# Expert rows scattered with their routing data, and the combine done inside the expert pass

## Chip, cores and metric

One Trainium2 chip; the program runs on 8 cores, each on its own 4096 tokens with its own copies of all weights. No data pass between cores. The metric is the time of the slowest core in device microseconds.

## What is computed

Post-norm attention over three neighbours, then a mixture of experts with 8 experts, 2 per token. The reference, cut to what matters:

```python
# x: (4, 8192, 1024), 16 heads of 64
xp = x @ Wp.T + bp
q = (xp @ Wq.T + bq) / 8; k = xp @ Wk.T + bk; v = xp @ Wv.T + bv
idx = [(i - 1) % s, i, (i + 1) % s]
attn = softmax(einsum('bshd,bsnhd->bshn', q, k[:, idx]))
x = layernorm(x + einsum('bshn,bsnhd->bshd', attn, v[:, idx]) @ Wo.T + bo)

p = sigmoid(x @ router_w.T)                  # 8 experts
top_w, sel = top_k(p, 2); top_w /= top_w.sum() + 1e-20
y_e = square(relu(x @ W1_e)) @ W2_e          # W1_e, W2_e: 1024 x 1024
out = layernorm(x + sum over the two chosen e of top_w * y_e)
```

## The kernel before

Each core goes through five stages, which follow each other.

**Fusing weights.** Wp is folded into Wq, Wk and Wv: `pe_fuse` (L516) runs 16 groups of 8 matmuls for each of the three (L527), and ACT evicts them to `cq`, `ck`, `cv` (L793). POOL loads the f32 weights with a cast to bf16 (`wp_sb`, `wx`, `wo`; L401 to L413), each as one transfer. Bias rows are computed along the way (`pe_bias_row` L506, L545) and split by DVE into two bf16 parts in `brow` (`dve_bias_row` L865). The columns of q, k and v are permuted on the host, so that heads are the innermost index.

**Attention.** 32 tiles of 128 tokens, in a loop over `a` whose parts are written out for each engine in order. PE transposes x (`pe_x`), projects k, v, q (`pe_p` L569, bias by a matmul with `sel2`, L580), transposes the mixed values (`pe_m_tr`), applies wo (`pe_wo`), transposes the normalized row (`pe_r_tr`) and computes router logits (`pe_r_mm`). ACT evicts. DVE multiplies q with three k tiles (L910), sums over the 64 of each head (`L915`, a view with the head as the outer index of a head-innermost tensor), does the softmax, the weighted sum (L938 to L947) and, with `r = po + x` (L962, once per tile), the statistics of the norm. ACT writes the normalized tile `r1n` in bf16 (L773).

Meanwhile POOL converts w1 and w2 to bf16 in DRAM, in 64 transfers of 1 MB of f32 (`convert` L336), and loads x two tiles at a time (`x_load` L347, L351).

For each group of four tiles DVE finds the two experts of each token (`dve_top2` L981), PE ranks tokens within an expert (`pe_rank`), and DVE turns that into slots (`dve_slots` L1008). POOL then scatters the token's number to a table in DRAM, `tokt`, by slot: eight indirect transfers per group, each of 128 entries of two bf16, 4 bytes (`scatter` L354, L358). SP stores `r1n` to `r1n_hbm` (L474), four tiles at a time.

**Table.** `dve_table` (L1022) computes which expert each of the 72 tiles (three lanes of 24) belongs to. SP reads the token table back (L479), PE picks from it (L720) and DVE makes the row indices `xidx_u` (L1079).

**Experts.** 72 tiles of up to 128 rows in the order of `tile_order` (L35), which deals tiles from three lanes; a lane keeps its w1 and w2 in SBUF. Per tile POOL gathers the rows of x from `r1n_hbm` (`x_gather` L364, four buffers) and the lane's next weights (`w_gather` L373; indices out of range, which move nothing, when the expert stays the same). PE transposes (L652), multiplies with w1 (L665), transposes a (L676), multiplies with w2 (L688). ACT applies relu (L858), copies aT (L830) and evicts y (L837); DVE copies xgT (L1096) and squares (L1105). SP stores y, 512 KB of f32, to `yslot` (L485).

**Combine.** 32 tiles of tokens: POOL gathers both y rows of each token (`y_gather` L387, L391), SP loads the residual row `rg` (L490), DVE adds with the two gates (L1139, L1141) and takes statistics, ACT normalizes (L849), SP stores two tiles at a time (L499).

POOL issues its transfers in program order; a wait there holds all that is behind it. The same holds for SP.

Of the kernel before, what the change touches and what calls it, by code (L numbers as in the profile page):

```python
# [23 lines left out]
NL = 3  # L24
LANE = 24
NS = NL * LANE
SKIP = 65536.0

# [3 lines left out]
RN = 8  # L32


def tile_order():  # L35
    left = [LANE] * NL
    order = []
    for lane in [0, 0, 0, 1] + [2, 1, 0] * NS:
        if left[lane]:
            order.append((lane, LANE - left[lane]))  # L40
            left[lane] -= 1
    return order


def build_program(T):
# [12 lines left out]
    bpw_h = din("bpw", [128, NCH * 64])  # L58
# [5 lines left out]
    cb_h = din("cb16", [128, 4 * 128 + 2 * NT])  # L64
    NCF = 8 + 8 + 8 + 32 + NS + 1 + 1 + 16
# [12 lines left out]
    out_pj = out_h.rearrange("(p j) d -> p j d", j=NT)  # L78
# [54 lines left out]
    brow = sb("brow_sb", [64, 3 * 1024], BF16)  # L133
# [24 lines left out]
    r1n = sb("r1n", [128, RN * 1024], BF16)  # L158
# [18 lines left out]
    sb = sbufs(pm)  # L177
    for i in range(1, NL):
        w1s.append(sb(f"w1_l{i}", [128, NCH * 1024], BF16))
        w2s.append(sb(f"w2_l{i}", [128, NCH * 1024], BF16))  # L180
    xg = sb("xg", [128, 4 * 1024], BF16)
# [4 lines left out]
    ysb = sb("ysb", [128, 3 * 1024], F32)  # L186
    n_e = sb("n_e", [128, 8], F32)
    tb1 = sb("tb1", [128, NS * 8], F32)
    tb2 = sb("tb2", [128, NS * 8], F32)
    tl_e = sb("tl_e", [128, 8], F32)  # L190
    ct_e = sb("ct_e", [128, 8], F32)
    on_e = sb("on_e", [128, 8], F32)
    bp_e = sb("bp_e", [128, 8], F32)
    el = sb("el", [128, 2], F32)
    bs_e = sb("bs_e", [128, 8], F32)
    rb = sb("rb", [128, 16], F32)
    rn = sb("rn", [128, 16], F32)
    rv = sb("rv", [128, 12], F32)
    pick = sb("pick", [128, 2 * NS], BF16)
# [1051 lines left out]
```

## Time and profile before

| | us |
|---|---|
| time, median of 3 | 1927.28 (1915.47 to 1931.46) |
| profiled execution, span of the slowest core | 1932.2 |
| spans of all cores | 1901.7 to 1932.2 |
| PE busy | 1337.5, 69% |
| DVE busy | 780.1, 40% |
| ACT busy | 604.8, 31% |
| POOL busy | 412.6, 21% |
| q0, POOL's transfers: packets' time as a share of 16 engines | 54.7%, 143.55 MB |
| q1, SP's transfers | 12.5%, 75.87 MB |

Times in the rows below count from the start of the span. In a timeline a row is: start, duration, engine, line, operation, output and inputs, shapes, count, and in brackets the idle time of the engine before it with what ended it ("issue" is a time in which no wait is seen).

### The profile page before, as it was taken

The numbers are of one execution on the slowest core, as the hardware profiler recorded it, in microseconds if no ns is written. First come the engines' busy times: TensorE is split into PE (matmuls) and PEld (weight loads), VectorE is DVE, ScalarE is ACT, GpSimd is POOL, SyncE is SP. The second block draws the span as 40 slices with busy tenths as digits, with TensorE's granted clock in tenths as the row PEclk, the third lists the DMA queues.
The fourth block names the chain that finished last, engine by engine and source line by source line (L and its number), as shares of the span: only waits on it lengthen the run. The fifth ranks groups of instructions, "written<-read, shape, count | busy, mean of one in ns | idle before, by whom it ended". The sixth has DMA issues, their size and how long they took to land.

```text
span 1932.2 us, 22738 instructions; the slowest of 8 cores (1901.7 to 1932.2 us)
## 1 busy us (share of the span) xinstructions
PE 1337.5 (69%) x7385; PEld 624.3 (32%) x7385; DVE 780.1 (40%) x1281; ACT 604.8 (31%) x1003; POOL 412.6 (21%) x438
## 2 busy tenths in 40 slices
PE   3988999387595875949672019999999999970000
PEld 1443444133242332414230004554555555530000
DVE  0112887266273644827381102111111111117776
ACT  1222444043141322314131003443444444433333
POOL 1100011102011020201002023333333333324332
PEclk9999999698697887969885559999999999995555
DMA  9599195999959899792204162735373345339997
GB/s 154 81 126 165 27 113 67 9 88 39 57 72 17 99 20 80 52 33 42 20 4 11 11 198 83 256 116 185 99 262 110 127 169 190 99 114 298 308 312 262
DMA packets 82957, 220.86 MB, mean 114 GB/s; under 512 B 26518, under 2 KB 27286, under 8 KB 77212
## 3 DMA queue, kind: packets, MB, share of 16 engines
q0 software_dynamic: 63392, 143.55, 54.7%
q1 hardware_dynamic: 19452, 75.87, 12.5%
q8 instruction: 63, 1.03, 0.3%
q14 instruction: 50, 0.41, 0.1%
HBM read 473.73 MB, written 96.63 MB: 295 GB/s over the span
## 4 chain that ended last, share of the span: by engine, by line
PE 52%; DMA 12%; another core or an unknown queue 12%; DVE 11%; issue 5%; ACT 4%; DVEq 3%; POOL 1%; ACTq 1%; SPq 0%; POOLq 0%
PE ps_o L688 12%; PE ps_j L665 11%; PE ps_j L583 11%; PE ps_o L606 4%; DMA rg<-r1n_hbm 4%; DVE scores L915 3%; PE ps_j L527 3%; DMA xg<-r1n_hbm,xidx_u 2%; DMA tokt<-cb_sb,slot_u 2%; PE ps_o L527 2%; PE ps_ta L652 2%; DMA wx<-wqt 2%; PE ps_tb L676 1%; PE ps_j L580 1%
## 5 line engine op out<-in xcount | busy, mean ns | idle before, releaser
L665 PE MATMUL ps_j<-w_l,xgT 128*128 128x512 bf16 x1152 | 264.2, 383 | 20.1 <-DMA w_l<-w1b,widx_u 20.1
L688 PE MATMUL ps_o<-w_l,aT 128*128 128x512 bf16 x1152 | 262.1, 381 | 2.1 <-ACT aT L830 1.6
L1105 DVE TENSOR_TENSOR a_sb<-hr 128x512 bf16<-128x512 bf16 x144 | 61.3, 426 | 478.1 <-ACT hr L858 478.1
L915 DVE TENSOR_REDUCE scores<-prod 128x48 f32<-128x3072 bf16 x32 | 182.2, 5695 | 2.9
L858 ACT ACTIVATE hr<-ps_j 128x512 bf16<-128x512 f32 x144 | 86.0, 597 | 240.8 <-PE ps_j L665 240.8
L665 PEld LDWEIGHTS ps_j<-w_l,xgT 128*128 128x128 bf16 x1152 | 110.6, 99 | 142.1 <-issue 25.4
L583 PE MATMUL ps_j<-cv,xT 128*128 128x512 bf16 x544 | 129.7, 391 | 32.0 <-ACT k_r L753 26.4
L688 PEld LDWEIGHTS ps_o<-w_l,aT 128*128 128x128 bf16 x1152 | 110.1, 98 | 122.8 <-issue 4.6
L837 ACT COPY ysb<-ps_o 128x512 f32<-128x512 f32 x144 | 84.4, 586 | 200.0 <-PE ps_o L688 200.0
L583 PE MATMUL ps_j<-cq,xT 128*128 128x512 bf16 x512 | 143.0, 430 | 0.0
L910 DVE TENSOR_TENSOR prod<-q_r,k_r 128x3072 bf16<-128x3072 bf16 (+2 forms) x42 | 56.9, 1376 | 205.4 <-ACT v_r L753 183.1
L358 POOL DMA_INDIRECT tokt<-cb_sb,slot_u x64 | 69.5, 1087 | 319.8 <-DVE slot_u L1019 304.4
L583 PE MATMUL ps_j<-ck,xT 128*128 128x512 bf16 x544 | 136.3, 395 | 0.3 <-issue 0.3
L606 PE MATMUL ps_o<-wo,mixT 128*128 128x512 bf16 x512 | 135.6, 412 | 0.0
L382 POOL DMA_INDIRECT w_l<-w2b,widx_u x72 | 71.1, 987 | 214.1 <-PE ps_o L688 203.2
L382 POOL DMA_INDIRECT w_l<-w1b,widx_u x72 | 71.2, 990 | 144.5 <-PE ps_j L665 132.0
L391 POOL DMA_INDIRECT yg<-yslot,yslot_u x64 | 66.2, 1034 | 127.2 <-DVE r L1141 100.8
L368 POOL DMA_INDIRECT xg<-r1n_hbm,xidx_u x72 | 73.6, 1023 | 75.1 <-DVE xidx_u L1079 55.9
L618 PE MATMUL ps_ta<-cb_sb,r1n 128*128 128x128 bf16 x256 | 23.2, 244 | 93.9 <-ACT r1n L773 75.3
L583 PEld LDWEIGHTS ps_j<-cv,xT 128*128 128x128 bf16 x544 | 53.8, 100 | 101.3 <-issue 40.9
L753 ACT CAST k_r<-ps_j 128x512 bf16<-128x512 f32 x68 | 39.7, 587 | 142.0 <-PE ps_j L583 84.1
L527 PE MATMUL ps_j<-wx,wp_sb 128*128 128x512 bf16 x240 | 57.3, 397 | 33.8 <-DMA wx<-wqt 33.8
(166 smaller groups left out, 1613.4 us busy)
## 6 DMA issues: line engine op xcount, KB each, us to landing
yslot<-ysb SPq DMA_DIRECT2D x72, 512.0 KB, 3.0
w1b<-w POOLq DMA_DIRECT2D x32, 512.0 KB, 13.8
w2b<-w POOLq DMA_DIRECT2D x32, 512.0 KB, 55.4
out<-ot SPq DMA_DIRECT2D x16, 1024.0 KB, 9.8
x_r<-xs POOLq DMA_DIRECT2D x16, 512.0 KB, 33.4
r1n_hbm<-r1n SPq DMA_DIRECT2D x8, 1024.0 KB, 30.3
rg<-r1n_hbm SPq DMA_DIRECT2D x32, 256.0 KB, 11.7
wp_sb<-wp POOLq DMA_DIRECT2D x1, 2048.0 KB, 19.0
```

The lines of the kernel that those rows point to most:

```text
L358: g.indirect_dma_start(out=tokt[:, :], out_offset=bass.IndirectOffsetOnAxis(ap=su[:, k * NT + j:k * NT + j + 1], axis=0), in_=cb[:, 512 + ...
L368: g.indirect_dma_start(out=c1024(xg, s % 4), out_offset=None, in_=r1n_hbm[:, :], in_offset=bass.IndirectOffsetOnAxis(ap=xi_u[:, t:t + 1], ...
L382: g.indirect_dma_start(out=dst[lane][:, :], out_offset=None, in_=src[:, :], in_offset=bass.IndirectOffsetOnAxis(ap=wi_u[:, t:t + 1], axis= ...
L391: g.indirect_dma_start(out=c1024(yg, (j % CR) * 2 + k), out_offset=None, in_=yslot[:, :], in_offset=bass.IndirectOffsetOnAxis(ap=yu[:, k * ...
L527: mm = pe.matmul(fbank(n), wp_sb[:, kc * 1024 + dc * 128:kc * 1024 + dc * 128 + 128], w[:, kc * 1024 + jg * 512:kc * 1024 + jg * 512 + 512 ...
L583: mm = pe.matmul(bank, xt[:, kc * 128:(kc + 1) * 128], PROJ[w][:, kc * 1024 + hf * 512:kc * 1024 + hf * 512 + 512], start=(kc == 0 and w = ...
L606: mm = pe.matmul(c512(po, hf), mt[:, kc * 128:(kc + 1) * 128], wo[:, kc * 1024 + hf * 512:kc * 1024 + hf * 512 + 512], start=False, stop=( ...
L665: mm = pe.matmul(pj[n % 3], xt[:, kc * 128:(kc + 1) * 128], w1s[lane][:, kc * 1024 + hf * 512:kc * 1024 + hf * 512 + 512], start=(kc == 0) ...
L688: mm = pe.matmul(c512(po, hf), at_[:, kc * 128:(kc + 1) * 128], w2s[lane][:, kc * 1024 + hf * 512:kc * 1024 + hf * 512 + 512], start=(kc = ...
L837: a_.copy(c512(c1024(ysb, s % 3), hf), c512(po, hf)).then_inc(y_ev, 1)
L858: a_.activation(c512(hr, n % 4), pj[n % 3], AF.Relu).then_inc(h_rl, 1)
L915: v.tensor_reduce(s48.rearrange("p (n h) -> p n h", h=NH), prod.rearrange("p (n d h) -> p n h d", n=3, h=NH), op=ALU.add, axis=AX.X)
```

## The change

The program is rewritten around one idea for the second half, with three smaller edits before it.

- Rows of `r1n` become 1088 bf16 wide (2176 bytes): 1024 values, then, as f32, the one-hot of each of the two experts with a tile count, two gates and the token's number. The scatter sends whole rows in expert order to `xsd` in DRAM, once for each of the two experts. `r1n` gets 12 buffers for 8. The table, its clearing, its read-back and the matmuls on it go, and so do the stores to `r1n_hbm`; the x gather now reads `xsd` at positions known without a table, and brings the routing data along.
- 71 tiles in lanes of 26, 23 and 22, sorted by a key. Each tile finds from its routing data (`dve_roles`, three tiles at a time) whether it is the first or the second visit of a token. ACT scales y by the gate while evicting it. A first visit scatters its y row to `acc` in DRAM, a second visit gathers that row, adds it and the residual (the x row, still in SBUF), normalizes and scatters the finished row to the output. Rows of the other kind have an index out of range and move nothing. The combine stage goes.
- wp, wqt, wkt, wvt and wot come as 40 f32 chunks of 512 KB from SP's queue through six buffers, cast by DVE. wp and wqt alternate; the first five groups of the first fusion run over the chunks as they land.
- q and k keep their natural order of columns (head outermost), so L915 sums over contiguous elements. Bias rows of q and k lie in one tensor, at partitions 0, 32 and 64, 96; the bias matmul contracts over 128 rows. In the loop `pe_wo` comes ahead of `pe_r_mm`, and 8 conversions are issued ahead of the loop, then 2 per iteration.

```diff
-LANE = 24
-NS = NL * LANE
+LANES = (26, 23, 22)
+KEY0 = (0, 10, 14)
+XG = 9   # x rows; also YR = 3, OR = 3, SG = 6, RN = 12
 def scatter(g, grp):
     g.wait_ge(d_sl, grp + 1)
...
             g.indirect_dma_start(
-                out=tokt[:, :],
-                out_offset=bass.IndirectOffsetOnAxis(ap=su[:, k * NT + j:k * NT + j + 1], axis=0),
-                in_=cb[:, 512 + 2 * j:514 + 2 * j], in_offset=None,
+                out=xsd[:, :],
+                out_offset=bass.IndirectOffsetOnAxis(ap=su[:, c0:c0 + 1], axis=0),
+                in_=r1f[:, s0:s0 + RW32].bitcast(U32), in_offset=None,
...
+def a_scatter(g, s):
+    g.wait_ge(y_ev, 2 * s + 2)
+    g.indirect_dma_start(out=acc[:, :], ... ia_u, s ... in_=c1024(ysb, s % YR) ...).then_inc(st_a[s % YR], 16)
+def a_gather(g, s):
+    g.wait_ge(d_role, s // 3 + 1)
+    if s >= YR:
+        g.wait_ge(n_y, s - YR + 1)
+    if s >= 1:
+        g.wait_ge(st_a[(s - 1) % YR], 16 * ((s - 1) // YR + 1))
+    g.indirect_dma_start(out=c1024(ya, s % YR) ..., in_=acc[:, :], ... io_u, s ...).then_inc(ld_a[s % YR], 16)
+def o_scatter(g, s):
+    g.wait_ge(n_o, s + 1)
+    g.indirect_dma_start(out=out_h[:, :], ... io_u, s ... in_=c1024(ot, s % OR) ...).then_inc(st_o[s % OR], 16)
...
 # POOL, the expert loop
 for s in range(NS):
-    lane, i = order[s]
-    if i + 1 < LANE:
-        w_gather(g, lane, i + 1, False)
-    if s >= 1:
-        lane, i = order[s - 1]
-        if i + 1 < LANE:
-            w_gather(g, lane, i + 1, True)
-    if s + 3 < NS:
-        x_gather(g, s + 3)
+    if s >= 1:
+        a_scatter(g, s - 1)
+    if XG - 1 <= s + 7 < NS:
+        x_gather(g, s + 7)
+    if s + 1 < NS:
+        w_next(g, s + 1, False)
+    a_gather(g, s)
+    if s >= 2:
+        o_scatter(g, s - 2)
+    w_next(g, s, True)
...
+def stage(sp, i):
+    if i >= SG:
+        sp.wait_ge(d_cast, i - SG + 1)
+    src, _, kc = chunk(i)
+    sp.dma_start(out=c1024(stg, i % SG), in_=wview(src)[:, kc, :]).then_inc(ld_s[i % SG], 16)
...
 def pe_fuse(pe):
+    for kc in range(NCH):
+        pe.wait_ge(d_cast, 2 * kc + 2)
+        for n in range(5):
+            mm = pe.matmul(fbank(n), wp_sb[...], wx[0][...], start=(kc == 0), stop=(kc == NCH - 1))
...
-        v.tensor_reduce(s48.rearrange("p (n h) -> p n h", h=NH),
-                        prod.rearrange("p (n d h) -> p n h d", n=3, h=NH), op=ALU.add, axis=AX.X)
+        v.tensor_reduce(s48, prod.rearrange("p (m d) -> p m d", d=DH), op=ALU.add, axis=AX.X)
...
+def dve_final(v, s):
+    r = c1024(r2, s % 2)
+    v.wait_ge(y_ev, 2 * s + 2)
+    v.wait_ge(ld_a[s % YR], 16 * (s // YR + 1))
+    if s >= 2:
+        v.wait_ge(n_o, s - 1)
+    v.tensor_tensor(r, c1024(ysb, s % YR), c1024(ya, s % YR), ALU.add)
+    v.drain()
+    v.tensor_tensor(r, r, xgrow(s), ALU.add).then_inc(n_y, 1)
+    v.drain()
+    dve_stats(v, r, ...).then_inc(n_ln, 1)
...
 # DVE, the expert loop
-for s in range(NS):
+for s in range(NS + 1):
     if s + 1 < NS:
         dve_sq(v, s + 1)
     if s + 2 < NS:
         dve_xg(v, s + 2)
+    if s >= 1:
+        dve_final(v, s - 1)
+    if (s + 2) % 3 == 0 and s + 2 < NS:
+        dve_roles(v, (s + 2) // 3)
...
 # ACT, the expert loop: aT(s), relu(s + 1), then
+    if s >= 2:
+        act_out(a_, s - 2)
+    if s < NS:
+        act_y(a_, s)
```

## Rows read from the trace of the kernel before

**Rows 1.** First line of the profile page.
```profile
span 1932.2 us, 22738 instructions; the slowest of 8 cores (1901.7 to 1932.2 us)
```

**Rows 2.** Engine time by stage: stretch, length, five engines, clock, DMA share, GB/s.
```profile
0.00:157.00 157.00, 107.40 (x529) 48.54 (x529) 22.30 (x40) 30.95 (x50) 17.89 (x30) 0.97 0.87 120
157.00:1027.00 870.00, 658.26 (x3372) 282.69 (x3371) 500.92 (x759) 271.23 (x459) 104.71 (x121) 0.86 0.78 54
1027.00:1159.00 132.00, 10.32 (x70) 5.70 (x70) 16.67 (x72) 5.36 (x9) 18.95 (x19) 0.54 0.43 81
1159.00:1728.00 569.00, 561.54 (x3416) 287.33 (x3416) 104.94 (x218) 234.68 (x357) 204.84 (x205) 0.99 0.45 150
1728.00:1932.00 204.00, 0.00 (x0) 0.00 (x0) 135.31 (x192) 62.55 (x129) 66.21 (x64) 0.51 0.89 291
1400.00:1600.00 200.00, 199.33 (x1226) 102.50 (x1225) 36.33 (x75) 84.45 (x128) 76.17 (x77) 1.00 0.48 164
```

**Rows 3.** Timeline of PE, 30 to 160 us.
```profile
33.79 8.21 PE L527 MATMUL ps_j<-wx,wp_sb 128*128 128x512 bf16 x24 [33.79 <-DMA wx<-wqt]
...
64.38 1.91 PE L511 MATMUL ps_r<-wx,bpw_sb 128*64 128x512 bf16 x8
...
135.47 1.74 PE L538 MATMUL ps_r<-bpw_sb,wx 128*128 128x1 bf16 x64
...
156.87 0.60 PE L580 MATMUL ps_j<-brow_sb,cb_sb 64*128 64x512 bf16 x1
```

**Rows 4.** Timeline of DVE, L962 alone: first, two neighbours, last of 32.
```profile
213.18 1.23 DVE L962 TENSOR_TENSOR r<-ps_o,x_r 128x1024 f32<-128x1024 f32 x1
...
268.43 1.22 DVE L962 TENSOR_TENSOR r<-ps_o,x_r 128x1024 f32<-128x1024 f32 x1
...
287.04 1.22 DVE L962 TENSOR_TENSOR r<-ps_o,x_r 128x1024 f32<-128x1024 f32 x1
...
1027.31 1.23 DVE L962 TENSOR_TENSOR r<-ps_o,x_r 128x1024 f32<-128x1024 f32 x1 [11.37 <-PE ps_o L606]
```

**Rows 5.** Engine time in two stretches of 10 us, columns as in rows 2.
```profile
350.00:360.00 10.00, 0.27 (x1) 0.00 (x0) 0.00 (x0) 0.00 (x0) 0.00 (x0) 0.51 2.40 7
410.00:420.00 10.00, 9.46 (x61) 4.50 (x59) 6.04 (x5) 6.47 (x11) 0.68 (x1) 1.00 1.00 171
```

**Rows 6.** Timelines of POOL and SP: the last table scatter, the table's read-back.
```profile
1065.92 0.98 POOL L358 DMA_INDIRECT tokt<-cb_sb,slot_u  x1 [0.27 <-issue]
...
1118.23 0.79 SPq L479 DMA_DIRECT2D tabs<-tokt  x2
```

**Rows 7.** Timelines of ACT, POOL and PE, 1030 to 1166 us.
```profile
1043.28 0.20 ACT L765 ACTIVATE mv<-mv 128x1 f32<-128x1 f32 x1 [12.28 <-issue]
...
1057.18 0.98 POOL L358 DMA_INDIRECT tokt<-cb_sb,slot_u  x1 [30.47 <-DVE slot_u L1019]
...
1159.01 5.38 PE L665 MATMUL ps_j<-w_l,xgT 128*128 128x512 bf16 x16 [20.15 <-DMA w_l<-w1b,widx_u]
```

**Rows 8.** Timeline of POOL: scatters of one group, and a gather.
```profile
336.29 2.26 POOL L358 DMA_INDIRECT tokt<-cb_sb,slot_u  x1 [0.27 <-issue]
...
340.06 0.97 POOL L358 DMA_INDIRECT tokt<-cb_sb,slot_u  x1 [0.27 <-issue]
...
1225.59 1.02 POOL L368 DMA_INDIRECT xg<-r1n_hbm,xidx_u  x1 [0.27 <-issue]
```

**Rows 9.** DMA issues: tensors, queue, count, KB each, median us to landing.
```profile
yslot<-ysb SPq DMA_DIRECT2D x72, 512.0 KB, 3.0
...
xg<-r1n_hbm,xidx_u POOLq DMA_INDIRECT x72, 4.1
```

**Rows 10.** Groups of instructions by line and form: busy us, mean ns, idle before.
```profile
L915 DVE TENSOR_REDUCE scores<-prod 128x48 f32<-128x3072 bf16 x32 | 182.2, 5695 | 2.9
...
L1139 DVE SCALAR_TENSOR_TENSOR r<-yg,gts,rg 128x1024 f32<-128x1024 f32 x32 | 41.4, 1294 | 60.3 <-DMA rg<-r1n_hbm 38.4 <-DMA yg<-yslot,yslot_u 20.4
```

More of the change, by code:

```diff
@@ L23 @@
 CAP = 4096
-NL = 3
-LANE = 24
-NS = NL * LANE
+EROWS = E * CAP
 SKIP = 65536.0
+ROW = 1088
+RW32 = ROW // 2
+M_OH = 512
+M_G = 530
+M_TOK = 532
+LANES = (26, 23, 22)
+NL = len(LANES)
+NS = sum(LANES)
+START = tuple(sum(LANES[:i]) for i in range(NL))
+KEY0 = (0, 10, 14)
 KR = 6
@@ L31, with key_of @@
 XP = 4
-RN = 8
-def tile_order():
[L36 to L42, printed above, removed]
+RN = 12
+SG = 6
+XG = 9
+YR = 3
+OR = 3
+CF_EOFF = 0
+CF_E = 8
+CF_8ME = 16
+CF_128M = 24
+CF_T = 56
+CF_TP = CF_T + NS
+CF_KEY = CF_TP + NS
+CF_TOK = CF_KEY + NS
+CF_P = CF_TOK + NT
+NCF = CF_P + 1
+def key_of(lane, i):
+    return 3 * i + KEY0[lane]
+def tile_order():
+    return sorted(((lane, i) for lane in range(NL) for i in range(LANES[lane])),
+                  key=lambda t: key_of(*t))
 def build_program(T):
@@ L230, in build_program @@
     b_ev = sem("b_ev")
-    b_z = sem("b_z")
     x_tr = sem("x_tr")
@@ L417, in gpsimd_program @@
         c = 0
-        g.wait_ge(st_z, 16)
+        for _ in range(8):
+            convert(g, c)
+            c += 1
         for a in range(NA + 4):
@@ L421, in gpsimd_program @@
                 x_load(g, (a + 3) // 2)
-            for _ in range(3 if a < 8 else 2):
+            for _ in range(2):
                 if c < NCV:
@@ new lines, in gpsimd_program @@
+            if XG - 1 <= s + 7 < NS:
[6 more added lines that the diff above has]
+            w_next(g, s, True)
+        o_scatter(g, NS - 2)
+        o_scatter(g, NS - 1)
+    def sync_program(sp):
+        for i in range(16):
+            stage(sp, i)
+            if i == 3:
+                sp.dma_start(out=cf, in_=cf_h).then_inc(b_ld, 16)
+                sp.dma_start(out=bvs, in_=bv_h).then_inc(b_ld, 16)
+                for row, base, cols in ((0, 0, 0), (1, 64, 0), (2, 0, 1024)):
+                    for q in (base, base + 32):
+                        sp.dma_start(out=brf[q:q + 1, cols:cols + 1024],
+                                     in_=brow_h[row:row + 1, :]).then_inc(b_ld, 16)
+        for i in range(16, 40):
+            stage(sp, i)
+        sp.wait_ge(d_z, 1)
+        sp.dma_start(out=xsd[EROWS:EROWS + 1, :], in_=zrow.bitcast(U32)).then_inc(st_z, 16)
@@ L1020, in dve_slots @@
[L1020 to L1027 removed]
+        v.tensor_copy(pos2[:, 0:32], pr[:, 64:96])
+        if grp == NG - 1:
+            v.tensor_copy(n_e[:, 0:8], pr[:, 96:104])
+        v.tensor_tensor(ge8(pos2[:, 32:64], 4), ge8(pr[:, 64:96], 4), per_e(c_eoff, 4),
+                        ALU.add).then_inc(d_ps, 1)
@@ L1066, in dve_table @@
-        v.tensor_scalar(bt, e_t, 128.0, c_p, ALU.mult, ALU.add)
-        v.drain()
-        for i in range(1, NL):
-            v.memset(same[:, i * LANE:i * LANE + 1], 0.0)
+        for i in range(NL):
+            v.memset(same[:, START[i]:START[i] + 1], 0.0)
         v.drain()
@@ L1124, in vector_program @@
         dve_sq(v, 0)
-        for s in range(NS):
+        dve_roles(v, 0)
+        for s in range(NS + 1):
             if s + 1 < NS:
```

860 lines of the change are left out of this document (462 added, 398 removed).

## The prediction

> **What bounds the kernel now.** The span of the profiled execution is 1932.2 us [rows 1]; the median of the runs shown is 1927.28, so I sum against the span and take 5 us off at the end. The first view to read is the table of engine time by stage [rows 2]; it shows that the stages have different limits. In the expert stage (1159 to 1728) PE is busy 561.54 of 569.00 us at clock 0.99: PE sets it. In the last stage (1728 to 1932) PE does nothing and the DMA engines are 0.89 busy at 291 GB/s: the combine is traffic. The stage 1027 to 1159 has 10.32 us of PE in 132. In the attention stage (157 to 1027) no engine is full, PE 658 and DVE 501 of 870, while the DMA share is 0.78 at only 54 GB/s.
>
> So the second view is the pace of the attention loop, one L962 per iteration [rows 4]. The first is at 213.18, the last, the 32nd, at 1027.31: 814.1 us over 31 intervals, 26.3 each. Yet 268.43 to 287.04 is 18.6. The third view, engine time in two stretches of 10 us [rows 5], shows the difference. At 410 PE works 9.46 of 10 us although the DMA share is 1.00 at 171 GB/s; at 350 every engine has stopped, with 7 GB/s moved. (A share above 1 comes of long packets, counted where they start.) A full queue of large transfers doesn't stop the loop; something else does, and it came some 10 us after eight table scatters of 128 entries of 4 bytes [rows 8]. The end of the loop shows the same alone: the last of the scatters is issued at 1065.92 and SP, which waits for them, goes on at 1118.23 [rows 6]: 52.3 us for 1024 entries of 4 bytes, 0.051 us each. I read it as the narrow writes blocking the memory for everything else, the fetch of instructions too: ACT stood 12.28 us between two instructions without a wait [rows 7].
>
> The Trainium skill, "DMA: Bandwidth & Descriptors", section Specifications, says that below 512 bytes a transfer becomes a read-modify-write. By that rule rows of 2176 bytes cost their bytes and no more; the trace shows the narrow half alone, so the other half is a rival below.
>
> **The change, stage by stage.**
>
> *Start.* PE begins at 33.79, when all of wp and wqt (8 MB of f32) has landed; 16 groups last to 64.38, 1.9 us each [rows 3]. After, they come as sixteen f32 chunks in pairs, and five groups accumulate as pairs land. 8 MB at the 291 GB/s of the combine [rows 2] are 28.8 us; as before they end at 34. I take 30, 1 us for the last pair's matmuls and 11 groups of 1.9: 52, 12 earlier. From 64.38 to 135.47 two more fusions follow, unchanged [rows 3]; their chunks come while PE works. Forty casts on DVE cost at most 1.29 us each, what an f32 pass over 1024 with two inputs takes [rows 10]: 52 us, of which 24 lie before PE's second fusion and arrive faster than one per 1.5 us. DVE is busy 22 of 157 us there [rows 2]. From 135.47 to 156.87 lie 21.4 us of bias rows and first transposes [rows 3]. The transposes now lie earlier, beside evictions; the 32 bias matmuls (7.6 us at the groups' 0.24) and a DVE round trip of about 3 move behind the first k and v: 10 saved. Together 22 (bounds 10 and 28). If a late chunk holds DVE, its bias rows stop PE's: that is the lower bound.
>
> *Attention.* The 64 narrow scatters, the table's clearing and the eight stores of r1n go; 64 scatters of 128 rows of 2176 bytes come, 2.2 MB a group, 13 us of DMA at 171 GB/s [rows 5] out of a group's 74. They are issued as the old ones, at 0.97 + 0.27 us [rows 8]; queued behind them on POOL are x loads and conversions, with two loads of reserve. L915 takes 5695 ns over a strided view [rows 10]; contiguous I bound it by 5.7 and, at 1.26 ns an element as L1139 runs 1024 in 1294 ns, 3.9. I take 3.9: 1.8 us of DVE an iteration. In the 18.6 us intervals PE is the limit, so this is worth 0 there; it buys room for the wider routing work. If DVE were the limit it would be worth at most 31 x 1.8 = 56. The bias matmul contracts over 128 rows for 64 with the same columns: 0. Moving wo ahead of the router's matmuls leaves PE's sum alone. So 31 x 18.6 = 577 in place of 814: 237 saved, with 19.8 an iteration as the worse bound (614) for routing groups that disturb the loop. First L962 at 213 - 22 = 191, last at 768.
>
> *Between loop and experts.* From the last L962 to the last group's first scatter are 1057.18 - 1027.31 = 29.9 us, of which 12.28 the stall [rows 7]: 17.6, and 3 for more slot instructions. Eight issues end 10 us later [rows 6 and 8]. Landing: 4.1 as for an x gather [rows 9], bounds 3.0 and 8.3; not 52. Reading the token table back, four matmuls and the copies go. Then a gather (4.1), a transpose and copy (2), and the second gather behind 2 MB of w2 (7 us at 291 GB/s): PE starts experts at about 768 + 48 = 816. Before, the steady pace starts at 1159.01, after 20.15 us for the second load of w1 [rows 7]; now the first four tiles share a lane whose w1 is there.
>
> *Experts.* Before: 71 tiles from 1159 in 569 us. A steady tile is 48 PE instructions; 1226 in 200 us make 25.5 tiles, 7.83 each [rows 2]. Per tile after, from rows 2: PE 199.33 / 25.5 = 7.8. ACT 84.45 / 25.5 = 3.3 plus the combine's 62.55 / 32 = 2.0: 5.3. DVE 36.33 / 25.5 = 1.4 plus 135.31 / 32 = 4.2 plus a third of some 14 small role instructions, about 1.2 with their drains: 6.8 busy, near 7.5 with all drains. POOL had three indirect issues per tile and gets six: x gather, two weights, acc scatter, acc gather, out scatter, at 0.99 + 0.27 [rows 8]: 7.6. Bytes: 164 GB/s x 7.83 us = 1.28 MB a tile; off goes the 0.52 MB store, on come three passes of 4096 rows of 4 KB, 0.71 MB: share 0.48 to 0.56. Three engines now stand at 7.5 to 7.8, in queues that wait on each other. The tightest ring: POOL's gather of acc for tile s+1 waits until the scatter of tile s has landed, behind it on POOL are the out scatter, a weight gather and the next acc scatter. The ring lasts L + 3 x 1.26 = L + 3.8, where L is the landing of the scatter. No row shows a wide scatter; nearest are the gather of 256 KB, 4.1, and the store of 512 KB, 3.0 [rows 9]. L = 4.1 gives 7.9, just above PE. I take 8.1 a tile for the third tile's role work and 16 weight transfers which land ahead of a scatter. To the 569 (8.0 a tile with its own hiccups) I add 0.25 x 71 = 18 and 10 for the swaps: 597. End of PE: 1413.
>
> *Combine.* 204 us go [rows 2]. A tail stays: eviction, two adds, statistics (4.2), normalization (2.0), issue and landing (1.3 + 4): 13, and 4 for the cold clock at the first tiles. Sum: 816 + 597 + 17 = 1430 of span, 1425 as a time; I say 1430.
>
> **The rivals.**
>
> *A. The sum above*: three engines side by side, 8.0 to 8.6 a tile, 1370 to 1475.
>
> *B. POOL becomes the limit by waiting for DVE.* In rows 8 one scatter took 2.26 us instead of 0.97; DVE was in a bf16 product of two SBUF tensors. After, DVE has per tile two f32 adds (1.29 each) and two squares, 3.4 of 7.8 us: 44% of the six issues meet one and lose on average half of 1.29. 6 x 0.44 x 0.65 = 1.7, so 9.3 a tile: 660 in place of 597, 1490. Against it: L1139 has two SBUF tensors too, and gathers beside it kept to about 1.03. The Trainium skill, "SBUF — State Buffer", section "Who interferes with whom", says that a Vector instruction with two SBUF inputs contends with a GpSimd instruction that reads SBUF. By that rule B is the forecast; the trace agrees with it in the product and not in L1139.
>
> *C. A scattered row costs by the row.* At 0.051 us a write, whatever its width, the loop keeps its 26.3 (+237), the end keeps its 52, and in the experts an acc scatter lands 128 x 0.051 = 6.5 later: L = 10.6, ring 14.4, 71 x 14.4 = 1022 for 597. 1430 + 237 + 48 + 425 = 2140, slower. It decides from L = 11.5 on with a fast loop: 71 x 15.3 = 1086, then 1920. For it: the only scatter to memory in the trace behaves so. Against: 128 rows of 4 KB, in order, land in 3.0 [rows 9].
>
> *D. The stalls are of the conversions, not of the table.* 32 MB still pass through the queue in the loop; then 237 stay: 1667. Against: rows 5 at 410, PE busy at a full queue.
>
> **How the numbers follow.** A 0.62, B 0.25, D 0.09, C 0.04. The likeliest gives 1430. The range 1370 to 1560 takes A whole and most of B, and leaves about 0.2 out (D, C, a worse B). A measurement here can tell about 1% from no change. A, B and D are faster: 0.96; C is slower, 0.03, or by a milder price within 1%, 0.01.
>
> **What would show it.** Right: L962 every 18.6 us without a stretch of stopped engines; first expert matmul near 816; the transposes of a (L676) every 7.8 to 8.6; no stage after the experts. B shows as indirect issues of 1.5 us and more, C as scatters that land in 10 us, D as stopped stretches while only conversions run. The forecast is wrong most easily in L and in POOL's issue time: each 0.1 us a tile is 7 us.

## The result, and the profile after

The changed kernel takes 1539.67 us (median of 4 runs, 1530.7 to 1552.47) beside 1929.37 for the kernel before: a ratio of 0.798, 95% interval 0.790 to 0.806. The forecast was 1430. The profiled execution is the slowest of the four, with a span of 1550.7 us [rows 1 for before].

The first view is the span and clock of every core of the changed kernel.

```profile
core 0: 1465.5 us, clock 0.940
...
core 5: 1550.7 us, clock 0.930
...
die 0 (median of its cores): 1461.7 us, clock 0.939
die 1 (median of its cores): 1523.7 us, clock 0.933
```

Cores 4 to 7 are 62 us longer. In the kernels that keep all traffic to `acc`, the engines of one die's cores (4 to 7 on this chip, 0 to 3 on another) pause now and then in the expert stage: they stand without a wait whose end the profile can name. So the comparisons below go by a core of the other die, the quiet one, and by the slowest core only where the text says so.

The table of engine time by stage, core 0 of the changed kernel (stretch, length, five engines, clock, DMA share, GB/s), answers to [rows 2].

```profile
0.00:145.00 145.00, 111.54 (x530) 47.85 (x530) 43.21 (x74) 33.29 (x54) 14.27 (x25) 0.96 0.95 217
145.00:745.00 600.00, 558.89 (x3445) 279.89 (x3443) 450.52 (x865) 270.56 (x461) 112.20 (x127) 0.97 0.50 87
745.00:812.00 67.00, 27.91 (x141) 13.36 (x142) 15.35 (x37) 8.79 (x13) 25.08 (x25) 0.65 0.63 214
812.00:1450.00 638.00, 564.95 (x3268) 281.18 (x3266) 421.46 (x942) 358.16 (x619) 436.52 (x401) 0.95 0.47 151
```

Attention is now PE's: 559 of 600 us. In the expert stage PE has 565 of 638. POOL's issues take 437, 6.2 a tile; with the gap of some 0.3 us before each of six, which the forecast's 7.6 a tile counts too, that is by estimate 8.0 of the 9.0 us of a tile. POOL is about as full as forecast.

Three summaries by line on core 0 (count: shortest, median, longest in ns, first and last start in us): the residual add, one per iteration [rows 4], the eviction of the transposed `a`, one per expert tile, and the store to `acc`.

```profile
L1062 DVE TENSOR_TENSOR r<-ps_o,x_r x32: 1215/1219/1226, 200.4 to 719.1; 128x1024 f32<-128x1024 f32 x32
...
L887 ACT COPY aT<-ps_tb x71: 1002/1006/1012, 770.6 to 1442.5; 128x1024 bf16<-128x1024 bf16 x71
...
L432 POOL DMA_INDIRECT acc<-ysb,ia_u x70: 972/1012/2057, 804.9 to 1443.5; - x70
```

PE's first expert matmul starts at 762.4 and its last at 1447.0. Against the forecast's sum core 0 has: first add 200.4 for 191 (+9); loop 518.7 for 577 (-58); loop to first expert matmul 43 for 48 (-5); experts 685 for 597 (+88); tail 18 for 17 (+1). That makes 1430 + 35 = 1465. On core 5 the terms are 208.2 (+17), 534.3 (-43), 46 (-2), 744 (+147) and 18 (+1): 1550. So the loop came out faster than forecast and the experts slower, on the slowest core by 147 us.

Where the experts lose time on core 0 is seen in the waits of 812 to 1400 (engine, line, who ended the wait: total us, times, longest).

```profile
DVE r L1271 <- DMA ya<-acc,io_u: 143.7, 45, 9.4
...
PE ps_tb L753 <- DVE a_sb L1263: 65.9, 22, 8.2
POOL ya L443 <- DMA acc<-ysb,ia_u: 59.9, 18, 6.7
```

And one slow tile there, in the timeline (start, duration, engine, instruction, idle before and its releaser):

```profile
881.65 1.21 POOL L416 DMA_INDIRECT w_l<-w1b,widx_u  x1 [0.30 <-issue]
883.29 0.99 POOL L443 DMA_INDIRECT ya<-acc,io_u  x1 [0.43 <-issue]
...
887.22 1.00 POOL L432 DMA_INDIRECT acc<-ysb,ia_u  x1 [0.31 <-issue]
...
892.83 1.23 DVE L1271 TENSOR_TENSOR r<-ysb,ya 128x1024 f32<-128x1024 f32 x1 [8.48 <-DMA ya<-acc,io_u]
...
895.18 1.03 POOL L443 DMA_INDIRECT ya<-acc,io_u  x1 [4.31 <-DMA acc<-ysb,ia_u]
...
901.30 1.01 PE L753 MATMUL ps_tb<-cb_sb,a_sb 128*128 128x128 bf16 x8 [7.15 <-DVE a_sb L1263]
```

A weight gather goes out at 881.65. The gather from `acc` of 883.29 is behind it in the same queue and lands 9.5 us later, at 892.83. DVE stands 8.48 us at the late add, the squares of the next tile stand behind the add, and PE waits 7.15 for them. Meanwhile the store of 887.22 lets POOL go on at 895.18, after holding it for 4.31.

Such a wait also costs afterwards. PE's granted clock is 0.50, the lower of its two levels, from 898 to 902, and the 16 matmuls that start at 902.11 take 4.54 us where 3.62 is usual.

### The profile page after: what moved, and what is told of

Its sections match the earlier page's. It is cut to its first block, busy times and chain, and to the rows that moved or that the text cites. A ratio compares the mean times of both kernels' runs of the same rounds, so it can differ in the third digit from the quotient of the medians.

```text
span 1550.7 us, 24693 instructions; the slowest of 8 cores (1448.3 to 1550.7 us)
## 1 busy us (share of the span) xinstructions
PE 1283.8 (83%) x7381; PEld 623.5 (40%) x7381; DVE 935.3 (60%) x1922; ACT 668.1 (43%) x1154; POOL 591.0 (38%) x578
## 4 chain that ended last, share of the span: by engine, by line
PE 61%; another core or an unknown queue 10%; DVE 7%; issue 7%; DMA 6%; ACT 4%; DVEq 3%; ACTq 1%; POOL 0%; POOLq 0%; SPq 0%
PE ps_j L655 19%; PE ps_j L742 13%; PE ps_o L765 11%; PE ps_o L680 6%; PE ps_j L580 2%; DMA stg<-wot 2%; DMA stg<-wqt 2%; PE ps_j L652 2%; PE ps_tb L753 1%; DMA w_l<-w1b,widx_u 1%; PE ps_o L580 1%; DVE scores L1016 1%; ACT hr L881 1%; ACTq L834 1%
## 5 line engine op out<-in xcount | busy, mean ns | idle before, releaser
L742 PE MATMUL ps_j<-w_l,xgT 128*128 128x512 bf16 x1136 | 279.0, 401 | 45.3 <-DVE xgT L1254 20.7
L896 ACT ACTIVATE ysb<-ps_o,gsel 128x512 f32<-128x512 f32 x142 | 93.8, 680 | 156.0 <-remote 114.9
L390 POOL DMA_INDIRECT xsd<-r1n,slot_u x64 | 72.9, 1138 | 220.8 <-DVE r1n L1134 205.4
L655 PE MATMUL ps_j<-cq,xT 128*128 128x512 bf16 x512 | 120.9, 379 | 0.0
L1016 DVE TENSOR_REDUCE scores<-prod 128x48 f32<-128x3072 bf16 x32 | 107.3, 3353 | 2.9
L443 POOL DMA_INDIRECT ya<-acc,io_u x71 | 80.9, 1139 | 69.9 <-DMA acc<-ysb,ia_u 42.4
L1011 DVE TENSOR_TENSOR prod<-q_r,k_r 128x3072 bf16<-128x3072 bf16 (+2 forms) x42 | 56.9, 1375 | 77.2 <-ACT v_r L825 76.6
L1271 DVE TENSOR_TENSOR r<-ysb,ya 128x1024 f32<-128x1024 f32 x71 | 86.4, 1217 | 19.4 <-issue 11.1
L450 POOL DMA_INDIRECT out<-ot,io_u x71 | 78.3, 1103 | 36.9 <-ACT ot L906 18.1
L811 ACT COPY xT<-ps_ta 128x1024 bf16<-128x1024 bf16 x34 | 34.4, 1012 | 133.1 <-PE ps_ta L639 86.4
L906 ACT ACTIVATE ot<-r,mv 128x1024 f32<-128x1024 f32 x71 | 88.2, 1242 | 5.3 <-issue 0.5
```

What stands on the lines that cost most here:

```text
L443: g.indirect_dma_start(out=c1024(ya, s % YR).bitcast(U32), out_offset=None, in_=acc[:, :], in_offset=bass.IndirectOffsetOnAxis(ap=role_col ...
L450: g.indirect_dma_start(out=out_h[:, :], out_offset=bass.IndirectOffsetOnAxis(ap=role_col(io_u, s), axis=0), in_=c1024(ot, s % OR), in_offs ...
L655: mm = pe.matmul(bank, xt[:, kc * 128:(kc + 1) * 128], PROJ[w][:, kc * 1024 + hf * 512:kc * 1024 + hf * 512 + 512], start=(kc == 0 and w = ...
L742: mm = pe.matmul(pj[n % 3], xt[:, kc * 128:(kc + 1) * 128], w1s[lane][:, kc * 1024 + hf * 512:kc * 1024 + hf * 512 + 512], start=(kc == 0) ...
L896: a_.activation(c512(c1024(ysb, s % YR), hf), c512(po, hf), AF.Copy, scale=role_col(gsel, s)).then_inc(y_ev, 1)
L906: a_.activation(c1024(ot, s % OR), c1024(r2, s % 2), AF.Identity, bias=v[:, 5:6], scale=v[:, 4:5]).then_inc(n_o, 1)
```

## The experiments

Steps are means over the 70 intervals between the 71 copies of `aT`, the first interval included.

**e1_slack: the final add one tile later.**
```diff
-            if s >= 1:
-                dve_final(v, s - 1)
+            if s >= 2:
+                dve_final(v, s - 2)
...
-                act_out(a_, s - 2)
+                act_out(a_, s - 3)
```


> Only the order is changed: the final adds of a tile (L1271), its normalisation and its output scatter come one tile later, with one more ysb buffer and one row gather less ahead; all traffic stays. Theory 1 (the second visit's data, store to acc, landing, gather from acc, queue behind the 2 MB weight loads, and the late add holds DVE's squares of the next tile): the 15 to 16 us tiles at weight changes on cores 0 to 3 shrink, the 70 tile steps there go from 9.4-9.6 us to 8.0-8.5, some 70 to 110 us off those cores' spans. Theory 2 (POOL held by DVE's two-input adds, rival B): the instructions are the same, so 9.4-9.6 stays. Theory 3 (on cores 4 to 7 the scattered writes stop whole engines): cores 4 to 7 keep steps of 9.5 or more and the slowest core stays near 1500; without theory 3 they fall to the level of cores 0 to 3.

A miss: cores 0 to 3 step at 9.27 to 9.40 us, and DVE still waits for the landing. The summary of the copy on core 0:

```profile
L889 ACT COPY aT<-ps_tb x71: 1002/1005/1014, 796.6 to 1454.6; 128x1024 bf16<-128x1024 bf16 x71
```

A later reader alone hardly helps: the mean of cores 0 to 3 is 9.34, for 9.45 in the changed kernel. POOL's own order is unchanged: its gather still waits for the store just issued (63.1 us in 17 waits), and everything queued behind that gather on POOL comes late, weights among it (PE waits 46.7 us for w1 in 10 waits).

**e2_order: lane 0's skipped gather ahead of the first weights of lanes 1 and 2.**
```diff
-        w_gather(g, 1, 0, False)
-        w_gather(g, 1, 0, True)
...
+        w_next(g, 0, False)
+        w_gather(g, 1, 0, False)
+        w_gather(g, 1, 0, True)
...
-        w_next(g, 0, False)
```


> Only the order of POOL's first gathers is changed: the gather that is skipped for lane 0's second tile goes ahead of the first weights of lanes 1 and 2 (8 MB). If the 18.6 us wait for w_l before the second tile is that place in the queue, the step from the first to the second tile falls from 27-33 us to 8-14 on every core and each span by 15 to 22 us. If it is the bandwidth of the first loads (all 12 MB must land in any order), the wait moves to tiles 4 and 5 and the spans stay within 5 us.

The wait moved by one tile, sooner than the second theory put it. The changed kernel on core 0 (timeline of PE), and below it this one:

```profile
792.63 6.33 PE L742 MATMUL ps_j<-w_l,xgT 128*128 128x512 bf16 x16 [22.15 <-DMA w_l<-w1b,widx_u]
```
```profile
792.25 3.61 PE L742 MATMUL ps_j<-w_l,xgT 128*128 128x512 bf16 x16 [1.04 <-DMA w_l<-w1b,widx_u]
819.97 5.75 PE L742 MATMUL ps_j<-w_l,xgT 128*128 128x512 bf16 x16 [19.76 <-DMA w_l<-w1b,widx_u]
```

The second tile waits 1.04 us instead of 22.15, and the third, whose skipped gather is now the first behind the 8 MB, waits 19.76. Nothing is gained: the first four steps take 54.6 to 56.9 us on cores 0 to 3, for 53.5 to 56.4 in the changed kernel. A gather that moves nothing still waits its turn in the queue.

**e3_noacc: no traffic to `acc`.**
```diff
-                a_scatter(g, s - 1)
...
-            a_gather(g, s)
...
-        v.wait_ge(ld_a[s % YR], 16 * (s // YR + 1))
```


> Left out: the stores to acc and the gathers from acc, so a token gets only its second visit's part (the adds still run, on zeros). Theory 1: with no second visit to wait for, cores 0 to 3 step at 7.8-8.2 us a tile, 95 to 120 us off their spans. Theory 2: POOL issues four instead of five or six scatters and gathers a tile, so it falls too, but the add still sits beside POOL and indirect issues of 1.1 us or more stay. Theory 3 by the stores to acc: the pauses of all engines on cores 4 to 7 go and those cores come to the level of cores 0 to 3, near 1370. Theory 3 by something else: cores 4 to 7 stay 40 us or more behind cores 0 to 3.

The summary of the copy of `aT` on core 0:

```profile
L882 ACT COPY aT<-ps_tb x71: 1002/1003/1012, 798.6 to 1369.9; 128x1024 bf16<-128x1024 bf16 x71
```

All eight cores step at 8.15 to 8.18, which is 7.8 after the first interval (33 us); the spans are 1363 to 1395 and no core pauses. DVE's two f32 adds are still there, beside four issues of POOL a tile. So the whole price above 7.8 comes with `acc`. How it is paid shows in the stretch from the fifth copy of `aT` to the last, 66 tiles, in the changed kernel and under it in this one (core 0, columns as above):

```profile
827.00:1442.00 615.00, 546.12 (x3159) 271.87 (x3157) 403.44 (x901) 343.74 (x595) 421.02 (x386) 0.94 0.48 152
```
```profile
856.00:1369.00 513.00, 509.77 (x3087) 264.36 (x3148) 399.17 (x901) 341.44 (x593) 282.91 (x254) 1.00 0.38 121
```

Of the 102 us PE stands 66 and is busy for 36 more: at a granted clock of 0.94 on the mean the same matmuls take longer than at 1.00.

**e4_noout: only the last tile's output rows are stored.**
```diff
-                o_scatter(g, s - 2)
...
-        o_scatter(g, NS - 2)
...
```


> Left out: the scatter of the output rows of all tiles but the last. Theory 1: cores 0 to 3 change by less than 30 us, as the ring of acc stays. Theory 2: POOL is 1.3 us a tile less busy and the steps fall to 8.3 or below. Theory 3 by the stores of out: the pauses on cores 4 to 7 go, those cores come within 15 us of cores 0 to 3; else they stay 40 us or more behind.

Cores 0 to 3 step at 8.50 to 8.75 and end 50 us earlier than the changed kernel's, more than theory 1 allowed; cores 4 to 7 stay 44 us or more behind. The output's stores too lie in the queue between the two halves of the ring, so this run doesn't tell the ring from POOL's time.

**e5_store: stores to `acc`, no gathers.**
```diff
-            a_gather(g, s)
...
-        v.wait_ge(ld_a[s % YR], 16 * (s // YR + 1))
```


> Left out: the gathers from acc, so a token gets only its second visit's part; the stores to acc stay, and ysb still waits for them. Without both, the step was 7.8 us on every core (e3_noacc). If the scattered stores themselves stop the engines, cores 4 to 7 keep pauses and steps of 9 us and more and lie 60 us or more above cores 0 to 3. If what costs is the way back (store, landing, gather, add), all cores step at 7.8 to 8.2 and the time is 1390 to 1420.

Between the two. Core 0 steps at 8.18, as without `acc`: stores for which only the reuse of their buffer waits cost the quiet die 0.02 us a tile. Core 5 steps at 8.71, and the slowest core ends 49 us after the slowest of the quiet die. The summary of the copy on core 0:

```profile
L886 ACT COPY aT<-ps_tb x71: 1002/1004/1012, 775.3 to 1347.6; 128x1024 bf16<-128x1024 bf16 x71
```

**e6_apart: the same traffic, no dependence.**
```diff
-            g.wait_ge(st_a[(s - 1) % YR], 16 * ((s - 1) // YR + 1))
...
-            out=c1024(ya, s % YR).bitcast(U32), out_offset=None, in_=acc[:, :],
+            out=c1024(ya, s % YR), out_offset=None, in_=xs[:, :],
```


> The gathers take rows of the same size and number from the input xs in place of acc, and so don't wait for the stores; a wrong row is added. All the traffic stays, the dependence goes. Theory 1 (waiting for the landing): cores 0 to 3 step at 7.8 to 8.3, 90 to 120 us below the changed kernel. If the traffic itself is the price (8 MB stored and 8 MB read beside the weights): cores 0 to 3 keep 9.2 to 9.6. The pauses on cores 4 to 7 go if they come from reading what has just been stored, and stay (steps above 9.5 there) if they come from the amount of scattered traffic.

The summary of the copy on core 0:

```profile
L885 ACT COPY aT<-ps_tb x71: 1002/1004/1012, 776.8 to 1382.2; 128x1024 bf16<-128x1024 bf16 x71
```

Core 0 steps at 8.65. With 9.60 on core 0 of the changed kernel, 8.18 with stores alone and 8.16 without `acc`, the 1.44 us a tile divide into 0.02 for the stores, 0.47 with the gathers and 0.95 for waiting until the store has landed: 66 of 100 us. Core 0 is the die's slowest; by the means of cores 0 to 3 (9.45, 8.66, 8.17, 8.15) the waiting is 0.80 of 1.30. The runs are of several chips, so a tenth either way says little. The 0.47 isn't traffic alone: DVE still waits 56.2 us for the gathers here, and POOL has its sixth issue back. On core 5 the steps are, from without `acc` to the changed kernel, 8.17, 8.71, 10.02 and 10.46: there the traffic is most of it.

**e7_rows64: the bias matmuls over 64 rows again.**
```diff
-                pe.matmul(bank, selq if w == 2 else selk, brow[:, hf * 512:hf * 512 + 512],
+                b0 = 0 if w == 2 else 64
+                pe.matmul(bank, (selq if w == 2 else selk)[b0:b0 + 64, :],
+                          brow[b0:b0 + 64, hf * 512:hf * 512 + 512], start=True, stop=False)
...
```


> Only the bias matmuls of q, k and wo are changed back to a contraction over 64 rows (six an iteration). In the kernel before, one with the 8 matmuls behind it took 2.16 us against 1.94 after. If that is what made the undisturbed iteration 18.6 us before, it goes here from 16.65 to 17.9-18.1 and the attention loop gets 37 to 45 us longer. If the order of wo and the router, or DVE's shorter sum of scores, made it, the iteration stays at 16.6 to 16.8.

The median iteration of core 0 goes from 16.64 to 18.03 us, its loop from 518.7 to 550.9 (the residual add's summary):

```profile
L1063 DVE TENSOR_TENSOR r<-ps_o,x_r x32: 1216/1218/1225, 207.2 to 758.1; 128x1024 f32<-128x1024 f32 x32
```

The timeline of PE shows it in one pair. The changed kernel on core 0, and under it the kernel before on core 0:

```profile
305.93 0.38 PE L652 MATMUL ps_j<-brow_sb,cb_sb 128*128 128x512 bf16 x1
306.14 1.89 PE L655 MATMUL ps_j<-cq,xT 128*128 128x512 bf16 x8
307.87 0.38 PE L652 MATMUL ps_j<-brow_sb,cb_sb 128*128 128x512 bf16 x1
```
```profile
288.33 0.39 PE L580 MATMUL ps_j<-brow_sb,cb_sb 64*128 64x512 bf16 x1
288.65 1.90 PE L583 MATMUL ps_j<-ck,xT 128*128 128x512 bf16 x8
290.49 0.39 PE L580 MATMUL ps_j<-brow_sb,cb_sb 64*128 64x512 bf16 x1
```

From one bias matmul to the next are 1.94 us after and 2.16 before, with the same durations shown: the 64-row matmul costs 0.22 us by standing between matmuls over 128 rows, and six of them 1.3 an iteration. The Trainium skill, "TensorEngine Tiling (Array Packing)", section Key Properties, says that a change of the tiling mode drains TensorE. The rows have 64*128 between 128*128, and 0.22 us for going there and back agrees with it; that a drain is what takes them no row shows.

**e8_narrow: the old table's writes beside the wide ones.**
```diff
+                g.indirect_dma_start(
+                    out=tab[:, :],
+                    out_offset=bass.IndirectOffsetOnAxis(ap=su[:, c0:c0 + 1], axis=0),
+                    in_=r1f[:, s0 + M_TOK:s0 + M_TOK + 1].bitcast(U32), in_offset=None,
+                    bounds_check=bnd_r, oob_is_err=True).then_inc(sc[grp % 2], 16)
...
```


> The changed kernel with the old table's writes added beside the wide ones: 64 scatters of 128 entries of 4 bytes to a table that nobody reads, on the same semaphores. If the narrow writes stopped the engines before, the iterations of the attention loop go back from 17 us to 23-26 on average, with stretches in which no engine works, and the first expert gather waits about 50 us more: 1540 becomes 1760 to 1880. If the conversions or the number of scatters did it, the 64 issues of 1.3 us on POOL change the time by less than 30 us.

The loop of core 0 takes 670.7 us, 152 more, and from the last add to the first copy of `aT` pass 91 us, 40 more. Its add, and two stretches by engine (core 0, columns as above):

```profile
L1068 DVE TENSOR_TENSOR r<-ps_o,x_r x32: 1216/1218/1225, 206.2 to 876.9; 128x1024 f32<-128x1024 f32 x32
```
```profile
578.00:597.00 19.00, 0.00 (x0) 0.00 (x0) 0.00 (x0) 0.00 (x0) 0.00 (x0) 0.50 1.05 71
916.00:947.00 31.00, 0.00 (x0) 0.00 (x0) 0.00 (x0) 0.00 (x0) 0.00 (x0) 0.50 0.69 32
```

For 19 us in mid-loop no engine starts one instruction while the DMA engines are full at 71 GB/s. It looks like [rows 5] at 350, but what ends it is a load of x. The loop's waits of PE for x on core 0 (206 to 877), and its longest on core 5 (220 to 929):

```profile
PE ps_ta L645 <- DMA x_r<-xs: 75.6, 5, 29.3
```
```profile
PE ps_j L661 <- issue: 60.0, 30, 16.0
```

On core 0 half of the 152 us are waits for x, whose loads share POOL's queue with the scatters: they land after a median of 46.6 us in this loop, 5.1 in the changed kernel's. On core 5, whose loop is 174 us longer, PE waits for no load of x; it stands, up to 16 us at a time, without a wait that the profile shows, as in the kernel before. So the narrow writes cost the time in two ways, and the second has no cause on record. The 64 wide scatters of 2176 bytes alone show neither. The second stretch is the program's own wait for the last scatters [rows 6].

**e9_bf16: half the bytes.**
```diff
-    acc = nc.dram_tensor("acc", [T, D], U32, kind="Internal").ap()
+    acc = nc.dram_tensor("acc", [T, D // 2], U32, kind="Internal").ap()
...
-    ysb = sb("ysb", [128, YR * 1024], F32)
-    ya = sb("ya", [128, YR * 1024], F32)
+    ysb = sb("ysb", [128, YR * 1024], BF16)
+    ya = sb("ya", [128, YR * 1024], BF16)
```


> One size is halved: ysb, ya and acc hold bf16, so stores to and gathers from acc move rows of 2048 bytes in place of 4096, as many as before; order and waits stay. If the price of the traffic goes by bytes, the part that e6_apart kept (0.45 us a tile on cores 0 to 3, 1.85 on cores 4 to 7) halves: cores 4 to 7 go from 10.4 to 9.3-9.7 us a tile, the slowest core 50 to 80 us down. If it goes by rows, cores 4 to 7 stay at 10.2 or more. The waits for landing on cores 0 to 3 (0.95 us a tile) stay in both cases: 9.2 to 9.5.

On this chip cores 4 to 7 are the quiet ones: 9.19 to 9.32 us, as expected of the waits. Cores 0 and 3 of the other die step at 10.1 and 11.0. Halving the bytes bought nothing there.

**e10_sched: stores and gathers of `acc` ahead of the weights.** On top of e1_slack:
```diff
+                a_gather(g, s - 1)
+                w_next(g, s - 1, True)
...
             if XG - 2 <= s + 6 < NS:
                 x_gather(g, s + 6)
             if s + 1 < NS:
                 w_next(g, s + 1, False)
-            a_gather(g, s)
+            if s < 4:
+                w_gather(g, 1 + s // 2, 0, s % 2 == 1)
             if s >= 3:
                 o_scatter(g, s - 3)
-            w_next(g, s, True)
```


> e1_slack with POOL's order changed: at the start of a step the store to acc, then the gather from acc for the tile just evicted (whose store was issued a step earlier), and only then the two weight gathers; the first weights of lanes 1 and 2 are issued one by one in the first four steps. Traffic is the same. Theory 1 (stores and gathers of acc wait behind weight loads in the shared queue): no 12 to 16 us tiles at weight changes on cores 0 to 3, their steps go from 9.4-9.6 to 8.4-8.7 (what e6_apart left), and the wait of 18 us near the start goes: 75 to 100 us off cores 0 to 3. If e1_slack's lack of effect means that the ring isn't about slack, 9.4 stays. Cores 4 to 7: their pauses come from the traffic, so 9.8 to 10.2 a tile; their gain is 30 to 60 us, most of it the wait near the start.

On the quiet die (4 to 7) the steps are 8.33 to 8.54 and the spans 1391 to 1423. Two rows of core 5, the summary of the copy and, from the waits of 812 to 1376, that of DVE's late add:

```profile
L888 ACT COPY aT<-ps_tb x71: 1004/1006/1013, 793.2 to 1376.6; 128x1024 bf16<-128x1024 bf16 x71
```
```profile
DVE r L1272 <- DMA ya<-acc,io_u: 30.6, 14, 6.6
```

DVE's wait for the gather falls from 143.7 us to 30.6. With all the traffic the steps are below the 8.60 to 8.79 of e6_apart's cores 0 to 3. What is left above 7.8 may be POOL's: its issues take 423 us from 843 to 1376 on core 5 and the short gaps before them 86 more: 508 of 533. That wasn't tried, nor the order without the slack. The wait near the start didn't go: the first four steps take 49 us on core 5, against 56 on core 0 of the changed kernel. The pausing cores 0 and 3 step at 9.9 and 10.3.

**e11_after and e12_best: the changed kernel, and e10_sched with e9_bf16, on one chip.**
```diff
-    ysb = sb("ysb", [128, YS * 1024], F32)
+    ysb = sb("ysb", [128, YS * 1024], BF16)
```


> The changed kernel as it is, as the measure for the next one on the same chip: 9.3 to 9.6 us a tile and spans of 1445 to 1475 on the die without pauses, the other die 40 to 100 us longer and setting the time, 1530 to 1600.

> e10_sched and e9_bf16 together: the order of POOL's gathers and stores, the final add a tile later, and rows of bf16 in acc. Theory 1 (waiting behind weight loads): 8.2 to 8.5 a tile and spans of 1375 to 1420 on the die without pauses, 50 to 80 us below the changed kernel there. The pauses of the other die come from scattered rows, as many as before: that die stays above 1460, and the time falls by 1 to 4% against the changed kernel. If bytes set the pauses after all, both dies come near 1420.

The changed kernel: 9.36 to 9.47 us a tile on the quiet die (4 to 7), spans 1446 to 1481 in the profiled execution; the other die 1501 to 1527; ratio to the kernel before 0.783 (0.774 to 0.793). The combination, in its own: 8.34 to 8.58 and spans 1387 to 1418 on the quiet die, some 60 us less, but 1499 to 1556 on the other, which is no less. Its times ran from 1557 to 1691, those of the changed kernel from 1528 to 1639. It doesn't beat the changed kernel: the better order is won on four cores, and the slowest core is one of the other four.

## Why the prediction was right, and where it was wrong

**The time: within the range, in part by luck.** Rival A, the sum, ends at 1475, and 1540 lies beyond it, in the part of the range that was there for B; B doesn't set the pace (below). On core 0 the sum misses by only 35 us because a loop 58 us too long in the forecast stands against experts 88 us too short.

**The narrow writes: the cause right, the mechanism not shown.** The step that carried the sum, 237 us for the stopped stretches, rests on the table's 4-byte writes, and e8_narrow brings 152 us of the loop and 40 of its end back with these writes alone. The reading "blocking the memory for everything else, the fetch of instructions too" stays a reading: on core 0 half of the 152 are late loads of x, and for the stops without a seen wait no row names a cause. Rival D (conversions) falls: the conversions ran in every kernel, and iterations of the changed kernel on core 0 lie between 12.1 and 21.1 us. The Trainium skill, "DMA: Bandwidth & Descriptors", section Specifications, has read-modify-write below 512 bytes; the runs agree that the width decides (4 bytes against 2176), and the price is the runs' own. Not all of before's excess is shown: core 0 went from 25.85 to 16.73 an iteration, of which the narrow writes give 4.9, 2.4 of them waits for x that the view of the kernel before doesn't have, and the 64-row matmuls 1.0 on the mean. So 3.2 or more (the stores of r1n, the table's clearing, r1n's wait below) weren't tried apart.

**Attention at 18.6: wrong.** "In the 18.6 us intervals PE is the limit" held, but not that PE's sum stays. The step that failed is "The bias matmul contracts over 128 rows for 64 with the same columns: 0": it was worth 1.3 us an iteration (e7_rows64). "Moving wo ahead of the router's matmuls leaves PE's sum alone" is probably the rest, 18.6 - 18.0: in the kernel before PE waited 0.58 us for r1n in the iteration at 287 of core 0, and after it transposes r1n without a wait. That was read, not tried. L915's successor came out at 3.35 us for the 3.9 taken.

**The start: wrong, by the wait that was named.** Two rows of PE and two of DVE on core 5 tell it; they answer to [rows 3].

```profile
58.76 1.89 PE L580 MATMUL ps_j<-wx,wp_sb 128*128 128x512 bf16 x8
...
111.61 3.57 PE L570 MATMUL ps_r<-wx,bpw_sb 128*128 128x512 bf16 x8 [13.38 <-DVE brow_sb L961]
```
```profile
101.66 0.69 DVE L560 CAST wo<-stg 128x1024 bf16<-128x1024 f32 x1 [4.21 <-DMA stg<-wot]
107.65 0.69 DVE L560 CAST wo<-stg 128x1024 bf16<-128x1024 f32 x1 [5.29 <-DMA stg<-wot]
```

The first fusion ends at 60.6, not 52: the last pair of chunks is used at 36.1 instead of 30, and the other 11 groups start only at 38.6 and take 2.0 each. ("Faster than one per 1.5 us" didn't fit the forecast's own rate: 512 KB at 291 GB/s are 1.8 us.) Then DVE waits for chunks of wo with the bias row queued behind the casts, and PE stands 13.38 us. "If a late chunk holds DVE, its bias rows stop PE's" was the lower bound of 10; the gain against the 213.18 of [rows 4] is 13 on core 0 and 5 on core 5, so the bound itself was too high there.

**Loop to experts: the sum held, a sentence in it didn't.** PE begins after 43 to 46 us for the 48 taken. But "the first four tiles share a lane whose w1 is there" overlooked that the skipped gather of the second tile is issued behind 8 MB of other weights: 22.15 us on core 0, 17.6 on core 5. The wait of [rows 7] stayed, and e2_order shows that it is a matter of the queue.

**Experts: the ring was right, its L wrong.** The prediction named the ring (POOL's gather for the next tile waits for the landing) and priced it with L = 4.1 and 28 us in all for role work, swaps and weights ahead of a scatter. The store of 887.22 took 8.0 us to land and the gather of 883.29 took 9.5. The failed term is that 28: on core 0 the waits for landing cost 0.95 us a tile, 66 us, and the gathers with what hangs on them 0.47, 33 us. In it is a term that the sum left out: the lower clock after each long wait, about 36 us, where the sum had 4 for the first tiles. That weights ahead are the cause is shown by e10_sched: with stores and gathers in front of them, and a tile more of slack, about 1 us a tile goes (9.36 to 9.60 against 8.33 to 8.54). Slack without the order gave about 0.1.

**The combine: right.** Its stage went, and the tail is 18 us for 17.

**Rival B: the mechanism is there, at a quarter of its price.** It was to show as indirect issues of 1.5 us and more. From the first copy of `aT` to the last on core 0, 27 of 405 issues are that long, and all 27 overlap one of the two f32 adds:

```profile
1000.02 1.23 DVE L1271 TENSOR_TENSOR r<-ysb,ya 128x1024 f32<-128x1024 f32 x1 [3.19 <-DMA ya<-acc,io_u]
1000.07 2.10 POOL L402 DMA_INDIRECT xg<-xsd,xidx_u  x1 [0.30 <-issue]
```

The rule that speaks for it, the Trainium skill, "SBUF — State Buffer", section "Who interferes with whom", says that an instruction of DVE with two SBUF inputs contends with one of GpSimd that reads SBUF; the trace agrees with it in these issues. The prediction put 1.7 us a tile on it; the time above 1.01 us an issue sums to 0.46, most issues meeting no add. It doesn't set the pace: in the changed kernel POOL waits 59.9 us for stores to land, and in e3_noacc, with 43 such issues, the step is 7.8.

**Rival C: not here.** A store to `acc` was to land in 10 us, and in e6_apart, where POOL doesn't wait for it, it lands, where the landing is seen, in a median of 3.4; the 8.0 above are the weights ahead of it. Stores alone cost 0.02 us a tile on the quiet die and 0.54 on core 5.

**The slowest core: not foreseen.** Core 0's sum misses by 35 us, core 5's by 120; of the 85 between them some 59 lie in the experts, 16 in the loop, 8 at the start and 3 between loop and experts. In the experts of core 5 ACT's eviction of y (L896) stands 114.9 us in 34 waits whose releaser the profile doesn't know ("remote"), on core 0 in none. ACT shows the same sign in the loop of the kernel before (L753 for k on core 7: 56.8 us); whether it is the same thing isn't shown. What makes the cores of one die pause stays open. They paused with gathers from `acc` or from another tensor of the same shape (10.0 us a tile), less with stores alone (8.7), and not at all without both; half the bytes changed nothing. Which die it is changes from chip to chip, and no row names what their engines wait for.

## What to carry to other kernels

A transfer issued behind large ones in the same queue came late in these runs, so a small transfer that something waits for belongs in front of the large ones that nobody needs yet, and a transfer that moves nothing still has its place in the line; giving its reader more time was of little use while the engine that issues it waited too. A wait costs more than its length where PE's clock falls by it. Replacing narrow scattered writes by whole rows paid here even at 544 times the bytes. A matmul's price includes what it does to its neighbours: cost it from start to start, not by its own duration.

## What the runs showed of the hardware that was not expected

- 64 scatters of 128 entries of 4 bytes cost 152 us in the loop of core 0 and 40 at its end. While they drain, loads in the same queue land after a median of 46.6 us for 5.1, and on core 5 PE stood up to 16 us at a time without a wait that the profile shows.
- A matmul over 64 rows between matmuls over 128 takes 0.22 us more than one over 128 rows, at the same shown duration (0.39 and 0.38).
- A gather whose indices are all out of range came 18 to 22 us late behind 8 MB.
- An indirect issue that starts while DVE adds two f32 rows of SBUF takes up to 2.1 us for 1.0: all 27 issues of 1.5 us and more in the expert stage of core 0 overlap such an add.
- With the same program and traffic, the cores of one die ran the expert tiles at 9.4 to 9.6 us and those of the other at 9.9 to 10.5, and the die differs between chips.
